# Expert routing with whole token rows scattered to slot order, and slot tiles turned by VectorE

**Profiler page.** One profiled execution on the slowest core, in us unless ns is written; L12 is line 12 of the kernel. 1 busy time (PEld: TensorE's weight loads), 2 busy tenths in 40 slices (PEclk: granted clock), 3 DMA queues, 4 the chain that ended last, 5 costly groups with the idle time before them and its releaser, 6 DMA issues.

```text
span 530.8 us, 11773 instructions
## 1 busy us (share of the span) xinstructions
PE 483.5 (91%) x3668; PEld 322.1 (61%) x3669; DVE 326.3 (61%) x763; ACT 184.8 (35%) x370; POOL 240.1 (45%) x302
## 2 busy tenths in 40 slices
PE   7986889999989899977879999999999999999980
PEld 6563658585858585845456666666666666666640
DVE  2587899898989898873744444444444444444440
ACT  2686555656565656432411111111111111111110
POOL 1102225252525252460426655566556665566651
PEclk9998999999999999989799999999999999999995
DMA  8992366878685767688534554444444444444442
GB/s 272 409 406 75 112 202 144 206 135 212 140 217 153 203 114 203 137 119 129 169 101 61 84 88 89 80 79 79 81 82 87 86 85 89 83 79 79 79 84 35
DMA packets 39996, 71.20 MB, mean 134 GB/s; under 512 B 11104, under 2 KB 11360, under 8 KB 39456
## 3 DMA queue, kind: packets, MB, share of 16 engines
q1 hardware_dynamic: 30048, 49.82, 36.1%
q0 software_dynamic: 9920, 21.01, 22.5%
HBM read 47.31 MB, written 23.50 MB: 133 GB/s over the span
## 4 chain that ended last, share of the span: by engine, by line
PE 42%; DVE 27%; DMA 15%; issue 7%; ACT 5%; POOL 1%; POOLq 1%; SPq 0%; DVEq 0%; ACTq 0%
DMA out<-rows,add_rows 12%; PE d_ps L1407 9%; PE u_ps L1390 8%; PE g_ps L1390 8%; DVE wr L819 6%; PE u_ps L1258 4%; PE xt_ps L1384 2%; DVE rows L1158 2%; DMA stage<-wsrc 2%; PE g_ps L1258 2%; DVE mask L969 2%; DVE wr L928 2%; DVE stats_x L935 2%; DVE wr L914 2%; PE sim_ps L1398 2%
## 5 line engine op out<-in xcount | busy, mean ns | idle before, releaser
L531 POOL DMA_INDIRECT out<-rows,add_rows x39 | 62.3, 1598 | 67.8 <-DVE rows L1158 57.8
L1407 PE MATMUL d_ps<-wr,stage 128*128 x351 | 82.1, 379 | 1.0 <-DVE stage L870 1.0
L1390 PE MATMUL u_ps<-wr,slots_t 128*128 x468 | 82.5, 313 | 0.0
L1390 PE MATMUL g_ps<-wr,slots_t 128*128 x468 | 76.2, 313 | 2.3 <-DVE slots_t L1139 1.4
L1158 DVE TENSOR_SCALAR rows<-d_ps,meta,ffn_gate 128x512 f32<-128x512 f32 x39 | 31.6, 810 | 61.8 <-DMA out<-rows,add_rows 56.7
L1258 PE MATMUL u_ps<-ring,ws 128*128 128x256 f16 x480 | 59.1, 281 | 9.1 <-DVE act_h L844 5.4
L1390 PEld LDWEIGHTS g_ps<-wr,slots_t 128*128 128x128 f16 x468 | 45.6, 98 | 31.6 <-issue 4.1
L1258 PEld LDWEIGHTS u_ps<-ring,ws 128*128 128x128 f16 x480 | 47.4, 100 | 20.3 <-DVE act_h L844 5.7
L870 DVE COPY stage<-sim_ps 128x768 f16<-128x768 f16 x39 | 21.8, 558 | 60.4 <-PE sim_ps L1398 60.4
L1407 PEld LDWEIGHTS d_ps<-wr,stage 128*128 128x128 f16 x351 | 34.3, 98 | 37.2 <-issue 1.2
L496 POOL DMA_INDIRECT ring<-hid_d,gather_rows x41 | 41.4, 1011 | 33.4 <-POOL gather_rows L492 32.1
(11 more groups left out here) (194 smaller groups left out, 716.6 us busy)
## 6 DMA issues: line engine op xcount, KB each, us to landing
stage<-wsrc SPq DMA_DIRECT2D x64, 272.0 KB, 4.1
wr<-ssrc SPq DMA_DIRECT2D x4, 1088.0 KB, 17.6
wr<-xT SPq DMA_DIRECT2D x4, 1024.0 KB, 11.4
wr<-x SPq DMA_DIRECT2D x8, 512.0 KB, 6.8
x_d<-wr SPq DMA_DIRECT2D x16, 256.0 KB, 4.8
rows<-x_d SPq DMA_DIRECT2D x16, 256.0 KB
out<-rows SPq DMA_DIRECT2D x16, 256.0 KB, 4.3
hid_d<-wr SPq DMA_DIRECT2D x9, 256.0 KB, 3.8
```

Source lines behind the costliest of these rows:

```text
L531: pool.indirect_dma_start(out=out, out_offset=bass.IndirectOffsetOnAxis(add_rows[:, 1 - r:2 - r], 0), in_=rows[:, 1 - r, :], in_offset=Non ...
L1390: mm = pe.matmul(ps[:, 0:F], xs[:, a, c, :], w[:, b, at + c * F:at + (c + 1) * F], start=(c == 0 and i == 0), stop=(c == HC - 1 and i == 2))
L1407: mm = pe.matmul(d_ps[:, p, :], act_t[:, p, a, c, :], w[:, b, DOWN + c * H:DOWN + (c + 1) * H], start=(c == 0 and i == 0), stop=(c == FC - ...
```

**Timings so far.**

- median of 3 runs: 534.89 us (534.59 to 538.19)
- the profiled execution: its time, its span: 532.63 us, 530.8 us
- PE, VectorE, GpSimd, ScalarE busy over the span: 91%, 61%, 45%, 35%
- PE, VectorE, GpSimd busy in 300 to 400 us (slot loop): 100.00, 46.06, 60.85 us
- DMA engines' busy share, 100 to 200 us and 300 to 400 us: 0.74 and 0.49
- PE and VectorE busy in 250 to 275 us: 18.66 and 13.38 us
- granted TensorE clock, 250 to 275 us and 300 to 400 us: 0.86 and 1.00 of full

**Reference program.**

```python
def ffn(x, gate_weight, w_gate, w_up, w_down, sw_gate, sw_up, sw_down):
    scores = softmax(x @ gate_weight.T)                 # T = 2048, E = 8
    topk_w, topk_idx = top_k(scores, 2)
    topk_w = topk_w / (sum(topk_w) + 1e-20)
    cw = zeros((T, E)).at[arange(T)[:, None], topk_idx].add(topk_w)
    g = silu(einsum('th,efh->tef', x, w_gate)) * einsum('th,efh->tef', x, w_up)   # H = 512, F = 352
    y = einsum('te,teh->th', cw, einsum('tef,ehf->teh', g, w_down))
    return y + (silu(x @ sw_gate.T) * (x @ sw_up.T)) @ sw_down.T

x = x + tanh(g_xattn) * attention_weights(layernorm(x), ctx)
x = x + tanh(g_ffn) * ffn(layernorm(x))
```

**Patch.** The row of a token's two halves is laid out in quarters (high and low of 128 elements each) behind a tail of 64 bytes that holds the token number and the eight experts' weights, zero where an expert was not chosen. For each pair GpSimd scatters these whole rows of 2112 bytes straight to their slots in DRAM (slots_d). The store in token order and the gather are gone. Unused slots of each expert's last tile get rows of zeros with token numbers past the end, by eight writes of 128 rows. A slot tile is loaded by SyncE with four plain DMAs, one for each quarter of the row, so that 32x32 transposes on VectorE turn it; the order of the gate and up weights' rows on the host fits that. The tail of the tile is loaded by itself, and VectorE reads the weight's column by the tile's expert. The halves and x_t moved to other overlays of the weight memory, with new waits on ScalarE before the expert weights are written there.

```diff
-AHEAD = 2
-TABLE = SLOT_TILES + AHEAD
-META_ROWS = E * T + 10 * P
+Q, L = 4, P // 4
+TABLE = SLOT_TILES + 1
+TAIL = 32
+ROW = TAIL + 2 * H
+SPAN = T + P
+SLOT_ROWS = E * SPAN + P
...
-                sp.dma_start(hid_tiles[2 * n + t], halves[t].rearrange("p s d -> p (s d)"))\
-                  .then_inc(tokens_stored[t], 16)
...
+            def write_pads(e):
+                row = sp.value_load(pad_rows[0:1, e:e + 1], min_val=0, max_val=SLOT_ROWS - P)
+                sp.dma_start(slots_d[ds(row, P), :], pad_row.bitcast(fp32)).then_inc(pads_written, 16)
+
             def load_meta(s, r):
                 if not (isinstance(s, int) and s < 2):
-                    sp.wait_ge(meta_loaded[r], 16 * (s // 2) if isinstance(s, int) else 8 * (s - r))
-                row = sp.value_load(tile_row[0:1, ds(s, 1)], min_val=0, max_val=META_ROWS - P)
-                sp.dma_start(meta[:, ds(s, 1), :].rearrange("p a k -> p (a k)"), meta_d[ds(row, P), :])\
-                  .then_inc(meta_loaded[r], 16)
+                    sp.wait_ge(rows_added, 16 * (s - 1))
+                row = sp.value_load(tile_row[0:1, ds(s, 1)], min_val=0, max_val=SLOT_ROWS - P)
+                sp.dma_start(meta[:, r, :], slots_d[ds(row, P), 0:TAIL // 2]).then_inc(meta_loaded[r], 16)
+
+            def regroup(s, r):
+                if not (isinstance(s, int) and s < 2):
+                    sp.wait_ge(tokens_left, s - 1)
+                row = sp.value_load(tile_row[0:1, ds(s, 1)], min_val=0, max_val=SLOT_ROWS - P)
+                for q in range(Q):
+                    at = TAIL // 2 + q * H // Q
+                    sp.dma_start(grouped[q * L:(q + 1) * L, r, :].bitcast(fp32).rearrange("j (b f) -> j b f", b=Q),
+                                 slots_d[ds(row, P), at:at + H // Q].rearrange("(b j) f -> j b f", b=Q))\
+                      .then_inc(slots_regrouped[r], 16)
...
             for u in range(4):
                 load_eighth(i + u)
+            sp.wait_ge(tables_ready, 1)
+            for e in range(E):
+                write_pads(e)
             store_out(NPAIR - 2, 0)
             load_eighth(i + 4)
             store_out(NPAIR - 2, 1)
             load_eighth(i + 5)
-            sp.wait_ge(tables_ready, 1)
-            sp.wait_ge(slots_scattered, 64 * NPAIR)
+            load_x1(NPAIR - 1, 0)
+            sp.wait_ge(cleared, 32)
+            sp.wait_ge(pads_written, 16 * E)
+            sp.wait_ge(slots_scattered[0], 64 * 4)
+            sp.wait_ge(slots_scattered[1], 64 * 4)
+            sp.wait_ge(up_ready, SHARED_UNITS - THIRDS)
+            regroup(0, 0)
+            regroup(1, 1)
+            load_eighth(i + 6)
+            load_x1(NPAIR - 1, 1)
+            for u in range(i + 7, EXPERT_CHUNKS):
+                load_eighth(u)
             load_meta(0, 0)
             load_meta(1, 1)
-            for u in range(i + 6, EXPERT_CHUNKS):
-                load_eighth(u)
...
             def scatter(m, t):
                 pool.wait_ge(slots_ready, m + 1)
+                pool.wait_ge(tokens_low, 2 * m + 2)
                 for c in range(2):
                     pool.indirect_dma_start(
-                        out=meta_d, out_offset=bass.IndirectOffsetOnAxis(slot_of[:, m, c, t:t + 1], 0),
-                        in_=slot_entry[:, m, t, c, :], in_offset=None).then_inc(slots_scattered, 16)
+                        out=slots_d, out_offset=bass.IndirectOffsetOnAxis(slot_of[:, m, c, t:t + 1], 0),
+                        in_=slot_rows(m, fp32)[:, t, :], in_offset=None).then_inc(slots_scattered[m // 4], 16)
...
-            def gather(s, r):
...
-                pool.indirect_dma_start(
-                    out=gathered[:, r, :, :].rearrange("p s d -> p (s d)"), out_offset=None, in_=hid_d,
-                    in_offset=bass.IndirectOffsetOnAxis(gather_rows[:, r:r + 1], 0)).then_inc(slots_gathered[r], 16)
...
+                tick(dve.tensor_tensor(masked_exp[:, :, 0:E], router_e[:, :, :], both[:, :, :], ALU.mult))
+                tick(dve.tensor_scalar(slot_rows(m, fp32)[:, :, 0].bitcast(i32), token_ids[:, :], PAIR * m, None, ALU.add))
...
             def slot_tokens_out(s, r):
-                dve.wait_ge(tokens_transposed, s + 1)
-                dve.tensor_copy(slots_t[:, r, :, :, :], xt_ps[:, :, :, :]).then_inc(tokens_left, 1)
+                if not (isinstance(s, int) and s == 0):
+                    dve.wait_ge(up_ready, SHARED_UNITS - 1 + s)
+                dve.wait_ge(slots_regrouped[r], 64 * (s // 2 + 1) if isinstance(s, int) else 32 * (s - r) + 64)
+                dve.transpose(slots_t[:, r, :, :, :].rearrange("p s c (b j) -> p b (s c) j", b=Q),
+                              grouped[:, r, :].rearrange("p (b k j) -> p b k j", b=Q, j=L)).then_inc(tokens_left, 1)
...
+                e = dve.value_load(tile_expert[0:1, ds(s - 1, 1)], min_val=0, max_val=E - 1)
+                dve.wait_ge(meta_loaded[1 - r], 16 * ((s - 1) // 2 + 1) if isinstance(s, int) else 8 * (s + r))
...
-                w = meta[:, ds(s - 1, 1), 1:2].rearrange("p a k -> p (a k)").bitcast(fp32)
+                w = meta[:, 1 - r, ds(e + 1, 1)]
...
-            def transpose_slot(s, r):
-                pe.wait_ge(slots_gathered[r], 16 * (s // 2 + 1) if isinstance(s, int) else 8 * (s - r) + 16)
...
-                for h in range(2):
-                    for c in range(HC):
-                        mm = pe.transpose(xt_ps[:, h, c, :], gathered[:, r, h, c * P:(c + 1) * P], id16[:, :])
-                mm.then_inc(tokens_transposed, 1)
...
-        parts = [by_row(m).reshape(P, HC * F) for m in (gate, up)]
+        parts = [m.T.reshape(Q, HC, L, F).transpose(0, 2, 1, 3).reshape(P, HC * F) for m in (gate, up)]
```

More of the change, by code:

```diff
@@ L87, in flamingo_block, with slot_rows, halves @@
         ctx_t = overlay(3, 0, B * I).rearrange("p (b i) -> p b i", b=B)
-        x_t = overlay(4, 0, B * HC * I).rearrange("p (b c i) -> p b c i", b=B, c=HC)
-        kv_keys = [overlay(4, B * HC * I, HC * DC).rearrange("p (c d) -> p c d", c=HC),
+        x_t = [overlay(4 + 3 * (b // 2), b % 2 * HC * I, HC * I).rearrange("p (c i) -> p c i", c=HC) for b in range(B)]
+        kv_keys = [overlay(3, B * I, HC * DC).rearrange("p (c d) -> p c d", c=HC),
                    overlay(3, B * I + 1312, HC * DC).rearrange("p (c d) -> p c d", c=HC)]
[L91 to L98, removed]
+        kv_t = overlay(5, 0, B * I).rearrange("p (b i) -> p b i", b=B)
+        xkv_t = overlay(5, B * I, B * I).rearrange("p (b i) -> p b i", b=B)
+        x_in = overlay(6, 0, 4 * H).rearrange("p (r t d) -> p r t d", r=2, t=2)
+        x1_buf = overlay(6, 4 * H, 2 * H).rearrange("p (t d) -> p t d", t=2)
+        gamma_b = overlay(6, 6 * H, H)
+        beta_b = overlay(6, 7 * H, H)
+        def slot_rows(m, dt=fp16):
+            per = ROW if dt == fp16 else ROW // 2
+            return overlay(4 + 3 * (m // 4), m % 4 * ROW, ROW, dt).rearrange("p (t n) -> p t n", t=2, n=per)
+        def halves(m, t):
+            return slot_rows(m)[:, t, TAIL:ROW].rearrange("p (q s i) -> p q s i", q=Q, s=2)
         stage_s = overlay(1, 0, SHARED).rearrange("p (c n) -> p c n", c=SHARED_CHUNKS)
@@ L112, in flamingo_block, with by_quadrant @@
         rows = sb("rows", [P, 2, H], fp32)
-        gathered = ring[:, 0, :, :, :, :].rearrange("p t s c n -> p t s (c n)")
-        halves = [halves0, halves1]
+        grouped = ring[:, 0, :, :, :, :].rearrange("p t s c n -> p t (s c n)")
+        def by_quadrant(rows_ap):
+            return rows_ap.rearrange("p (q i) -> p q i", q=Q)
         id32 = overlay(3, B * I + 1024, P)
@@ L166, in flamingo_block @@
         slot_of = sb("slot_of", [P, NPAIR, 2, 2], i32)
[L167 to L174, removed]
+        squares_out = slots_flat[:, 3 * P:3 * P + I].bitcast(mybir.dt.bfloat16)
+        token_ids = sb("token_ids", [P, 2], i32)
+        masked_exp = sb("masked_exp", [P, 2, TAIL // 2 - 1], fp32)
+        meta = sb("meta", [P, 2, TAIL // 2], fp32)
         tile_count = sb("tile_count", [1, 2, E], i32)
@@ L211, in flamingo_block @@
         x1_loaded = [sem(f"x1_loaded{t}") for t in range(2)]
-        tokens_stored = [sem(f"tokens_stored{t}") for t in range(2)]
         tokens_turned, tokens_in_psum = sem("tokens_turned"), sem("tokens_in_psum")
         out_stored = [sem(f"out_stored{t}") for t in range(2)]
-        cleared, slots_scattered, rows_added = sem("cleared"), sem("slots_scattered"), sem("rows_added")
+        cleared, rows_added = sem("cleared"), sem("rows_added")
+        slots_scattered = [sem(f"slots_scattered{g}") for g in range(2)]
         meta_loaded = [sem(f"meta_loaded{r}") for r in range(2)]
-        slots_gathered = [sem(f"slots_gathered{r}") for r in range(2)]
+        pads_written = sem("pads_written")
+        slots_regrouped = [sem(f"slots_regrouped{r}") for r in range(2)]
         kv_ready, kv_transposed, xkv_ready = sem("kv_ready"), sem("kv_transposed"), sem("xkv_ready")
         first_xkv_ready, sims_ready = sem("first_xkv_ready"), sem("sims_ready")
```

(88 more changed lines are left out.)

70 lines of the change are left out of this document (29 added, 41 removed).

**After the run.** The edit saved 1.0% of the run time.

The kernel after the change takes 530.48 us (median of 4 runs, 529.76 to 530.63); the kernel before, beside it, 536.46 us (4 runs, 534.59 to 538.19). The ratio is 0.990 with a 95% interval of 0.9868 to 0.9932: about 1% faster. The profiled execution took 530.51 us, its span is 528.5 us, against 530.8 us before. The profiled execution of the kernel before was a quick one (532.63 us against the median of 536.46), so the two traces differ by 2.3 us where the medians differ by 6.0.

The account below looks back on a forecast made before the run. PE was taken to bound the loop over 39 slot tiles, with the scatter-add chain the next limit. The sum was 535 - 17 + 4 - 9 + 11 + 2 = 526 us, range 513 to 543.

Parts of the forecast that it names:

- main gain: Loop over 39 slot tiles: eight token transposes leave PE, 0.45 us a tile, 38 x 0.45 is 17 us less.
- gain in the loop: Loop over slot tiles: 17 us less from PE's transposes, with 4 us allowed back at 0.1 us a tile.
- cost at the entry: Entry into the loop: 9 us less for the gather chain, 11 us more for pads, whole rows and early tile loads.
- quarter-row packets beside the scatter-adds: Loop: regrouped loads move the same bytes in four times as many packets; 0.1 us a tile allowed, 4 us in all.
- VectorE's longer turn: Loop: 32x32 transposes, perhaps 1.1 us, replace a copy of 0.68 us; VectorE is under half busy, so it should fit.
- The scatter-add chain: Loop, next limit: each add waits for the one before, 4.56 us to landing plus some 0.9, about 5.5 us a tile.
- The rival told against the forecast: Loop: quarter-row packets slow scatter-adds to 6.5 us; with a longer entry about 547 us; slower by over 1% given 0.23.
- the gather chain: Entry into the loop: the chain of first gathers goes, about 9 us less between the first and the steady tile.
- pads and whole rows: Entry: eight pad writes ahead of last weight chunks, whole-row final scatters, first tile loads issued before remaining chunks: 11 us more.
- The pair stage: Pair stage, ahead of the loop: small vector operations and about 4 MB more traffic, 2 us more.

**Why the prediction was right, and which term was mis-sized.**

**The direction and the main gain were right.** The forecast was 526 us against 535, a gain of 9 us, range 513 to 543. Measured were 530.5 us against 536.5, a ratio of 0.990 (0.9868 to 0.9932), 6 us less; whether the gain is over 1%, as thought likeliest, or just within it, the interval leaves open. The reason given was that PE bounds the loop over 39 slot tiles and loses 0.45 us of transposes in each. It is the whole of the gain: with the eight transposes put back on PE and all else as changed, a tile takes 6.33 us and the kernel 538.0 us, 0.7% more than the kernel before beside it (533.8 us). The sum came out 4.5 us low. Its gain in the loop was too large by 6 us and its cost at the entry too small by 2; a gain of 3 us at the end, which it did not have, covers part of that. So much of its nearness is luck.

**The loop paid less than half of what left PE.** The sum counted 17 us of gain in the loop and allowed 0.1 us a tile, 4 us, for quarter-row packets beside the scatter-adds, 13 us net. Between the third and the last gate product the gain was 7.0 us: 6.304 us a tile became 6.110, where PE's products alone need 5.86. The lost 0.25 us a tile is the main reason that the change gave 1% and not more. The forecast looked for a loss in data traffic; it is in PE's instruction stream. Before each gate product PE's sequencer (the part that reads the instructions and hands them to the engine) loads the tile's expert number from SBUF into a register. It comes to this load about 1.5 us before the down product ends, and some 0.65 us of other sequencer work follow it. A load of 0.30 us is hidden by that lead. In the steady loop it took 0.94 us (median; 0.62 to 1.06), because it starts 2.2 to 2.6 us behind the start of a scatter-add. So the first weight load of the gate product comes too late to overlap the down product, and at every third tile PE stands still for up to 0.4 us. Before the change the lead was 1.6 us and the load took 0.59 us (median), and nothing was lost. With the transposes put back the load took 0.75 to 1.19 us, but the lead was 1.6 to 2.0 us, and next to nothing was lost.

Two kernels show that this load is the cause. With the gate and up weights read at a fixed address, and so without this load, but with every add in place, the kernel took 522.8 us (533.8 for the kernel before beside it), and PE was busy through 300 to 400 us without a gap. With the add turned into a plain scatter, the loads fell to 0.30 us, a tile to 5.86 us and the time to 516.8 us (534.8 beside it). That the change's other parts are not needed for such a loss is shown by the kernel before with seven of its eight transposes left out: 0.39 us less on PE gave 0.11 us a tile there. About half of that loss lay ahead of the down product, where the load took 0.30 us, so there the slow load is not the whole account.

Runtime: NRT & Kernel Launch in the Trainium skill, section on instruction fetch mechanics, says of register loads from HBM that they are uncached round trips of some 200 ns a register. The loads here read SBUF, and a quiet one took 0.30 us, half as much again; the three times longer load at a certain time behind a scatter-add is what the measurement adds. DMA: Bandwidth & Descriptors in the Trainium skill, section on latency and other measured facts, gives a floor of about 600 ns for `tensor_load`; 0.30 us was measured here, so that doesn't hold in this kernel.

**VectorE's longer turn cost nothing.** The forecast said about 1.1 us in place of 0.68 us, and that it fits. It took 1.23 us, and cutting it to 0.43 us left the tile at 6.12 us. With the turn at full length and the register load gone PE had no gap between 300 and 400 us either. VectorE: DVE Perf Modes in the Trainium skill, section on the three transpose paths, says that VectorE turns blocks of 32x32 alone; the quarter layout of the rows is built on that, and no run here tries another block.

**The scatter-add chain was near, as said, but nearer than 5.5 us.** Each add waits for the landing of the one before. In the kernel without the gate's register load this chain came to bind, at 5.95 us a tile: 5.2 us to landing and some 0.8 us to the next start. The forecast took the landing from a chain row of 4.56 us. That row begins at the start of an add (433.03 us) and ends where VectorE starts the next row scaling (437.58); the add landed at 437.90 us, after that start, and what released VectorE was PE's down product, done at 437.33 us. In the kernel after the change the chain does not hold PE up: GpSimd waited for VectorE's rows in 25 cases of 33 and for a landing in 8. The rival told against the forecast, adds that slow the tile to 6.5 us, did not come about: they take 5.1 us to landing after the change and 4.9 before.

**The entry cost more than it gave, and both of its terms look too large.** The forecast took off 9 us for the gather chain and added 11 us for pads and whole rows, 2 us net. The trace shows 4.2 us, from the last router choice to the third gate product (51.9 to 56.1 us), where other traces of the same code before the loop show 53.7 to 57.2. Of it the first gate product comes 5.7 us later (39.9 us after the last router choice, then 45.6), and the stretch from the first to the third is 1.5 us shorter (12.0, then 10.5). The 9 us stood for waits between the first and the steady tile, but PE was busy for 10.7 us of the 12.0 there. In the kernel before it stood idle for the first tiles' tokens only here, 1.9 us in all:

```profile
267.54 1.96 PE L1390 MATMUL g_ps<-wr,slots_t 128*128 x12 [1.41 <-DVE slots_t L1139]
...
275.82 0.62 PE L1384 MATMUL xt_ps<-id,ring 128*128 128x128 f16 x8 [0.46 <-DMA ring<-hid_d,gather_rows]
```

SyncE spent 8.0 us issuing pads and 4.5 us issuing tile loads ahead of the last weight chunks. With the pads moved to GpSimd the first gate product came sooner than in any other kernel with the new routing (40.9 us after the last router choice), but the time showed no resolved change (ratio 0.9886, 0.9852 to 0.992), since the tile loads then waited for GpSimd's pads. With 1.9 us for the tokens gone and 4.2 us more in all, the additions cost about 6 us, an estimate from these two numbers, where the forecast had 11; what makes them up is not settled.

**The pair stage was a small term, as said.** Of the 2 us for it, 0.7 us are seen between the first and last router choice.

**One gain was not in the sum.** From the last gate product to the end the kernel takes 21.1 us in place of 24.3. The last two scatter-adds start 5.2 us apart (6.6 before), and the end comes 7.8 us after the last start (9.2 before). With the old gathers and fewer transposes the same figures are 6.5 and 9.5 us, with the new routing and the transposes back on PE 5.5 and 7.9, so it goes with the routing's other parts; which of them was not tried.

**What to carry to other kernels.**

When work is taken off an engine that is busy 100% of a loop, ask what its sequencer does between the instructions and how long that takes: register loads of data-dependent addresses are no busy time of any engine, and they come to light once the work that hid them is gone. Look at the longest such load, not the median, and at how long before it a DMA was started: here the same load took 0.3 or 0.9 us by that alone. To read such a value one stage ahead is a thing to try; it was not tried here.

A time on a chain from a start to an event is not a landing unless the waiter's other conditions had long been met. Compare it with the landing times of the DMA itself before it becomes a term of a sum. And a chain of waits ahead of a loop is not the time that the loop's engine loses: take the engine's own idle time there.

**What the runs showed of the hardware.**

- A register load from SBUF by PE's sequencer took 0.30 us as a rule and up to 1.06 us in the kernel after (1.19 us with the transposes put back). The slow ones all started 2.0 to 3.0 us after the start of an indirect scatter-add; in the kernel before they ended 3.3 us after it, whenever they had begun. With the same scatters without the add the longest of 68 was 0.41 us. VectorE's register loads of the same number took up to 0.71 us with the add (median 0.45; up to 1.04 us in the kernel with the fixed address) and 0.30 us without (longest 0.32). SyncE's loads of its own table stayed at 0.26 to 0.28 us in both.
- The add itself costs landing time and issue time. Landing of 128 rows of 2 KB, with the add and then without it:

```profile
DMA to landing us min/median/max: 4.8/5.1/5.4
```

```profile
DMA to landing us min/median/max: 2.7/3.0/3.6
```

  GpSimd is busy 1.56 us with the first kind and 0.98 us with the second.
- VectorE turned 128x1024 fp16 in 32x32 blocks in 1.23 us and 128x256 in 0.43 us.
- SyncE took 8.0 us to issue eight writes whose row number is read from SBUF, 1.0 us each, while GpSimd took 11.7 us for the same eight with one subtraction of 1.2 us among them (243.0 to 254.6 us).
